# Reciprocals of the two late attention subunits taken over 64 rows and 512 columns on VectorE

## The edit

The products that turn the denominators and those that spread the reciprocals are gone, with the small reciprocal and the broadcast copy. VectorE takes the reciprocal of rows 64 to 127 of `osum` (64 equal rows of denominators, 512 columns) into SBUF rows 0 to 63 and multiplies by that. In the last subunit's part after the loop, the order of VectorE's work changes as well: the reciprocal comes ahead of the addition of piece 4, and the normalisation ahead of that of piece 5.

```diff
--- before.py
+++ after.py
@@ -124,8 +124,7 @@
         centred = osum[:, 0, :]
         last_kept = [pf[:, 0, 0:HALF // 2], pf[:, 0, HALF // 2:HALF]]
 
-        rect_wide = [core_raw[:, i * QT // 2:(i + 1) * QT // 2, :].rearrange("p a b -> p (a b)").rearrange(
-            "p (t n) -> p t n", t=QT) for i in range(2)]
+        late_rec = [core_raw[0:KD, i * QT:(i + 1) * QT, :].rearrange("p a b -> p (a b)") for i in range(2)]
         late_centred, onorm_late = wo_raw[:, 0:CT - 1, :], wo_raw[:, PAIRS - 1, :]
         yh = ph[:].rearrange("p a b -> p (a b)")[:, 0:PADH * PADW].rearrange("p (r w) -> p r w", w=PADW)
         yl = pl[:].rearrange("p a b -> p (a b)")[:, 0:PADH * PADW].rearrange("p (r w) -> p r w", w=PADW)
@@ -140,8 +139,6 @@
         kv_bank = st_bank[0:2]
         v_bank = ob[:, 0, :].rearrange("p (m n) -> p m n", n=KD)
         first_max_bank = [st_bank[2], st_bank[3], ob[:, 0, :]]
-        sums_bank = ob[:, 0, :].rearrange("p (t n) -> p t n", t=QT)
-        rec_bank = [ob[0:KD, 0, :], ob[0:KD, 1, :]]
         y_bank, z_bank = [ob[:, 0, :], ob[:, 1, :]], [*st_bank[0:2], ring[:, 0, :]]
         last_bank = [st_bank[2], st_bank[3], ob[:, 0, :], ob[:, 1, :]]
 
@@ -200,8 +197,7 @@
         av_made, o_kept = sem("av_made"), sem("o_kept")
         sums_turned, rec_done = sem("sums_turned"), sem("rec_done")
         rec_stored, rec_spread = sem("rec_stored"), sem("rec_spread")
-        late_sums, late_rec_wide, late_rec_spread, late_norm = (
-            sem(n) for n in ("late_sums", "late_rec_wide", "late_rec_spread", "late_norm"))
+        late_rec_done, late_norm = sem("late_rec_done"), sem("late_norm")
         o_norm, o_hi, o_lo = sem("o_norm"), sem("o_hi"), sem("o_lo")
         op_made, x1_done = sem("op_made"), sem("x1_done")
         y_zeroed = sem("y_zeroed")
@@ -881,22 +877,6 @@
             def late_bank(n):
                 return ring_bank(("partial", n)) if n < 6 else st_bank[n - 6]
 
-            def late_denominators(i):
-                pe.wait_ge(o_kept, BROKEN + i + 1)
-                if i == 1:
-                    pe.wait_ge(late_norm, 1)
-                for t in range(QT):
-                    mm = pe.matmul(sums_bank[:, t, 0:1], osum[:, i, t * P:(t + 1) * P], ident[:, KD:KD + 1],
-                                   start=True, stop=True)
-                mm.then_inc(late_sums, 1)
-
-            def late_reciprocals(i):
-                pe.wait_ge(late_rec_wide, i + 1)
-                for t in range(QT):
-                    mm = pe.matmul(rec_bank[i][:, t * P:(t + 1) * P], rect_wide[i][:, t, :], ident[:],
-                                   start=True, stop=True)
-                mm.then_inc(late_rec_spread, 1)
-
             for g in range(G + LAG):
                 s, k = g // STEPS, g % STEPS
                 ahead = ahead_tiles(s, k)
@@ -933,10 +913,6 @@
                     ring_bank_free(("partial", n))
                     pe.wait_ge(o_lo, PAIRS + 2)
                     project_out(n, ring_bank(("partial", n)), range(2))
-                if (s, k) == (SUBS - 1, 2):
-                    late_denominators(0)
-                if (s, k) == (SUBS - 1, 3):
-                    late_reciprocals(0)
                 if (s, k) == (SUBS, 0):
                     pe.wait_ge(o_lo, PAIRS + 3)
                     for n in (4, 5):
@@ -957,10 +933,8 @@
             pe.wait_ge(o_lo, UNITS)
             last_pair(4)
             last_pair(5)
-            late_denominators(1)
             pe.wait_ge(exp_hi, G)
             project_out(6, late_bank(6), range(2))
-            late_reciprocals(1)
             project_out(6, late_bank(6), range(2, PAIRS - 1))
             project_out(7, late_bank(7), range(1))
             group_mean(n2, 2, st_bank[2])
@@ -1171,17 +1145,18 @@
                 centred_low(n2, c)
 
             def late_reciprocal(i):
-                dve.wait_ge(late_sums, i + 1)
-                dve.reciprocal(rect[:, i, :], sums_bank[:, :, 0]).then_inc(rec_done, 1)
-                dve.wait_ge(rec_done, BROKEN + i + 1)
-                dve.tensor_copy(rect_wide[i], rect[:, i, :].rearrange("p (t n) -> p t n", n=1).to_broadcast([P, QT, KD])
-                                ).then_inc(late_rec_wide, 1)
+
+                dve.wait_ge(o_kept, BROKEN + i + 1)
+                if i == 0:
+
+                    dve.wait_ge(core_lo, len(CORE_WEIGHTS_AT))
+                dve.reciprocal(late_rec[i], osum[KD:P, i, :]).then_inc(late_rec_done, 1)
 
             def late_normalised(i):
-                dve.wait_ge(late_rec_spread, i + 1)
+                dve.wait_ge(late_rec_done, i + 1)
                 for a in range(2):
                     mm = dve.tensor_tensor(onorm_late[a * KD:(a + 1) * KD, i * BLK:(i + 1) * BLK],
-                                           osum[0:KD, i, a * BLK:(a + 1) * BLK], rec_bank[i][:, a * BLK:(a + 1) * BLK],
+                                           osum[0:KD, i, a * BLK:(a + 1) * BLK], late_rec[i][:, a * BLK:(a + 1) * BLK],
                                            ALU.mult)
                 mm.then_inc(late_norm, 1)
 
@@ -1252,13 +1227,13 @@
                 statistics(n2, n)
 
             late_banks = [ring_bank(("partial", 4)), ring_bank(("partial", 5)), st_bank[0], st_bank[1]]
+            late_reciprocal(1)
             add_attention(4)
-            late_reciprocal(1)
+            late_normalised(1)
             add_attention(5)
             late_statistics(4)
-            late_normalised(1)
+            late_low(1)
             late_statistics(5)
-            late_low(1)
             mean_sum(n2, 2)
             spreads(n2, 2, st_bank[2])
             add_attention(6)
```

## The program it belongs to

```python
def _L0_conv_ref(x, query_proj, key_proj, value_proj, out_proj):
    ...
    attn = jax.nn.softmax(jnp.einsum('bnhk,bmk->bnhm', q, k), axis=-1)
    v = jnp.einsum('bmd,dv->bmv', rx, value_proj)
    o = jnp.einsum('bnhm,bmv->bnhv', attn, v)
    result = jnp.einsum('bnhv,dhv->bnd', o, out_proj)
    return result.reshape(s)
...
x = x + _L0_conv_ref(_gn(x), L0_conv_query_proj, L0_conv_key_proj, L0_conv_value_proj, L0_conv_out_proj)
x = x + _L1_conv_ref(_gn(x), L1_conv_first_factor, L1_conv_core_tensor, L1_conv_last_factor, L1_conv_bias)
```

## Where the time went without the edit

| what | value |
|---|---|
| median of the runs | 294.22 us |
| the profiled execution: its time | 292.71 us |
| the profiled execution: span of the slowest core | 290.9 us |
| PE, DVE, ACT, POOL busy | 96%, 73%, 59%, 53% |
| chain that ended last, by engine | PE 87%, DVE 7%, DMA 3% |
| granted TensorE clock, 240 to 264 us | 1.00 |
| TensorE busy in 248 to 252 us, in 252 to 256 us | 3.73, 3.54 us of 4 |
| VectorE, mean: addition of a late piece (128x512) | 0.69 us |
| VectorE, mean: statistics of a piece (128x512) | 0.69 us |
| VectorE, mean: a half normalised (64x256), two per subunit | 0.41 us |
| VectorE, mean: low part of a late slot (128x256) | 0.42 us |
| VectorE, mean: 128x1 operation on SBUF (L1062) | 154 ns |
| VectorE, mean: reciprocal of 128x4 on SBUF (L1208) | 170 ns |

### Profiler output for the unedited kernel

One profiled execution on the slowest core, in us unless ns is written; L12 is line 12 of the kernel. 1 busy time (PEld: TensorE's weight loads), 2 busy tenths in 40 slices (PEclk: granted clock), 3 DMA queues, 4 the chain that ended last, 5 costly groups with the idle time before them and its releaser, 6 DMA issues.

```text
span 290.9 us, 3698 instructions; the slowest of 8 cores (288.2 to 290.9 us)
## 1 busy us (share of the span) xinstructions
PE 280.0 (96%) x1225; PEld 228.9 (79%) x1225; DVE 212.8 (73%) x345; ACT 170.3 (59%) x208; POOL 155.4 (53%) x136
## 2 busy tenths in 40 slices
PE   7799999999999999999999999999999999989994
PEld 5577877878888888888888878888888888767893
DVE  1887899898768868985995887578766959575053
ACT  1484576676857767776775767555544884124001
POOL 5394357776625575772866566284343798041001
PEclk9759999999999999999999999999999999999999
DMA  6990130022004005002310400220000000000034
GB/s 166 305 296 0 32 80 0 3 67 62 19 25 104 18 1 127 3 19 54 74 21 2 126 1 21 70 59 21 0 1 18 1 20 0 0 0 3 0 146 145
DMA packets 14371, 15.35 MB, mean 53 GB/s; under 512 B 7952, under 2 KB 8976, under 8 KB 14224
## 3 DMA queue, kind: packets, MB, share of 16 engines
q1 hardware_dynamic: 14080, 14.85, 19.3%
q10 hardware_dynamic: 272, 0.26, 0.3%
HBM read 7.41 MB, written 2.13 MB: 33 GB/s over the span
## 4 chain that ended last, share of the span: by engine, by line
PE 87%; DVE 7%; DMA 3%; issue 1%; ACT 1%; SPq 0%; DVEq 0%
PE ring L762 10%; PE st L773 10%; PE st L780 10%; PE ob L799 9%; PE ob L795 9%; PE ob L796 9%; PE ring L277 4%; PE ring L278 4%; PE ring L279 4%; DMA x<-x 2%; DVE pl L1031 2%; PE st L831 2%; DVE nmax L1106 1%; PE st L277 1%; PE st L1016 1%; PE st L278 1%
## 5 line engine op out<-in xcount | busy, mean ns | idle before, releaser
L506 POOL TENSOR_TENSOR pl<-pf,ph 128x512 fp32r<-128x512 f32 x64 | 84.9, 1330 | 71.4 <-ACT ph L638 69.3
L1106 DVE TENSOR_REDUCE nmax<-ring 128x1 f32<-128x512 f32 x120 | 80.0, 683 | 19.0 <-PE ring L762 17.6
L638 ACT ACTIVATE ph<-st 128x1024 fp32r<-128x1024 f32 x64 | 65.6, 1025 | 35.9 <-PE ob L799 35.9
L635 ACT ACTIVATE pf<-st 128x1024 f32<-128x1024 f32 x64 | 65.8, 1028 | 19.5 <-PE st L780 13.1
L1031 DVE TENSOR_TENSOR pl<-pf,ph 128x512 fp32r<-128x512 f32 x64 | 69.6, 1089 | 0.7 <-ACT ph L638 0.3
L773 PE MATMUL st<-qa,ka 128*128 128x512 f32 x128 | 51.0, 398 | 0.0
L780 PE MATMUL st<-qb,kb 65*128 65x512 f32 x128 | 50.9, 397 | 0.0
L799 PE MATMUL ob<-pl,v 128*128 128x512 f32 x128 | 50.4, 394 | 0.4 <-DVE pl L1031 0.4
L795 PE MATMUL ob<-ph,v 128*128 128x512 f32 x128 | 50.6, 395 | 0.0
L796 PE MATMUL ob<-ph,v 128*128 128x512 f32 x128 | 50.2, 392 | 0.0
L762 PE MATMUL ring<-ka,qa 128*128 128x512 f32 x120 | 48.8, 410 | 1.2 <-DVE nmax L1106 1.2
(11 more groups left out here) (198 smaller groups left out, 384.1 us busy)
## 6 DMA issues: line engine op xcount, KB each, us to landing
qa<-qs SPq DMA_DIRECT2D x28, 128.0 KB, 2.9
x<-x SPq DMA_DIRECT2D x4, 512.0 KB, 7.1
qb<-qs SPq DMA_DIRECT2D x14, 128.0 KB, 2.5
rbc<-bounce SPq DMA_DIRECT2D x14, 128.0 KB, 3.4
out<-x SPq DMA_DIRECT2D x7, 256.0 KB, 2.2
wo_raw<-out_w SPq DMA_DIRECT2D x1, 1024.0 KB, 15.8
pf<-query_w SPq DMA_DIRECT2D x1, 768.0 KB, 12.5
core_raw<-core_w SPq DMA_DIRECT2D x1, 576.0 KB, 13.7
```

Source lines behind the costliest of these rows:

```text
L506: pool.tensor_tensor(pl[:, g % 2, cols], pf[:, g % 2, cols], ph[:, g % 2, cols].bitcast(F32), ALU.subtract).then_inc(low_pool, 1)
L635: act.activation(pf[:, g % 2, :], scores, ACT.Exp).then_inc(exp_full, 1)
L638: act.activation(ph[:, g % 2, :], scores, ACT.Exp).then_inc(exp_hi, 1)
L1106: dve.tensor_reduce(nmax2[:, t, j:j + 1], ring_bank(item), AX.X, ALU.max, negate=True).then_inc(max_read, 1)
```

## Measured

Run time went up by 2.0%.

| | median us | ratio to the kernel before, 95% interval |
|---|---|---|
| before | 294.25 | |
| after | 299.63 | 1.0197 (1.0166 to 1.0227) |

The kernel became slower by 5.4 us, above the top of the predicted range (298.8). The ratio is of fast runs, so a slow one of the kernel before (322.41 us) is left out of it. The profiled execution of the changed kernel took 299.93 us, with a span of 298.1 us on its slowest core.

What follows compares the result with a forecast made beforehand. The kernel was taken as bound by TensorE around the change, handing over to VectorE at two points. The mean sum near 256.9 instead of 255.56 gave about +1.3 us in all; forecast 295.8 us, range 293.2 to 298.8.

Steps and rivals of the forecast that it cites:

- The price of the reciprocal: VectorE's reciprocal of 64x512 in each late subunit: 2.5 to 4.3 us for 512 columns, likeliest 3.4.
- the work goes by columns and not by rows: VectorE's wide reciprocals: their time was said to follow the 512 columns, not the number of rows.
- the first late projection starts about 0.5 us later: First late subunit: reciprocal delays two low parts and a split by 2.8 us, some 2 us coming back through GpSimd.
- A fall after an idle stretch: TensorE's granted clock falling after its wait in the second subunit; this or a slow reciprocal would add 1 to 3 us.
- the sum of 1.3 us: Whole change: about 1.3 us slower, with the mean sum near 256.9 instead of 255.56.
- The second subunit: Last output kept at about 249.3 instead of 249.1, then about 7.5 us of VectorE work, mean sum near 256.9.
- TensorE's idle time: Second late subunit: TensorE, 1.8 us freer, waits some 3 us for VectorE's mean sum.
- The removed products: Two groups of eight small TensorE products per late subunit, 0.79 and 1.03 us: about 3.6 us saved, 4.3 with gaps.
- The opposite outcome that was named: Reciprocal's excess is fixed cost, 512 columns take 0.7 us, part of the 4.3 us saving stays: about 292.0 us.

## Review

### Why the prediction was wrong

**The main cause.** The changed kernel is slower because one reciprocal of 64x512 keeps VectorE for 3.35 us, twice, ahead of work that TensorE waits for. On the slowest core TensorE stands still for 3.07 us and 3.91 us, and after each of these waits its granted clock is for some 3 us at the lower of its two levels (0.50, that is 1.2 instead of 2.4 GHz), with products 0.43 us apart instead of 0.23. With a copy of the same size in place of the reciprocals and nothing else touched the kernel took 291.59 us against 299.63; with the reciprocals kept and both waits filled with products whose results nobody uses it took 296.35. So the reciprocals' length costs 8.0 us, 3.3 of them by the clock's fall. The rest of the change, with the copy in the reciprocals' place, brings only 2.7 us against the kernel before (294.24).

**The price of the reciprocal: right.** It was worked out as 2.5 to 4.3 us, likeliest 3.4, from what 128x4 reciprocals take beyond their neighbours. It took 3.35 us, 6.3 ns for each column, where an addition of 128x512 has (0.69 - 0.15) / 508 = 1.1 ns. The Trainium skill, "VectorE: DVE Perf Modes", section "First, the fixed hardware budget", says that the reciprocal is an iterative divide with a repeat count of 8. In this case's trace a column of it costs 6 times a column of the addition; no run shows whether the repeat count is the reason. That the middle of the estimate came within 0.05 us is in part luck: it was read from excesses of 16 and 30 ns, and the 128x4 reciprocals on SBUF alone vary from 164 to 180 ns. That the work goes by columns and not by rows was said too; no run varied the rows, so that stays untested.

**The step that failed: "the first late projection starts about 0.5 us later".** It started 2.7 us later (253.25 against 248.75, less the 1.78 us by which the traced core of the changed kernel was later already ahead of the change). The half microsecond was followed along VectorE, and VectorE was in fact that quick: its split for the projection ended only 0.2 us later (250.71 against 248.70, with the same 1.78 us taken off). GpSimd had done most of its own work beside the reciprocal, and the three 128x512 operations behind it took 1.32, 0.68 and 0.68 us instead of 1.78, 1.76 and 1.77. But the first thing behind the reciprocal was a low part that TensorE needed 16 products earlier in its own order. It stood there for 3.07 us, and then had these 16 products to do before the projection, whether or not the split was ready: 3.76 us even at the full clock, with which the projection still came 1.2 us later than before (250.82 in the kernel with the waits filled, whose core was 0.86 us later), and 5.36 us at the clock it had. With only the first of the two late subunits changed the kernel took 297.04 us, so the first subunit alone cost 2.8 us. In that run the clock fell behind the wait on five of the eight cores and stayed up on three, at the same wait of 3.1 us. From the last product ahead of the removed ones to the variance product of the second group norm the three lost 1.0 us against the kernel before, the five 2.6 to 3.9 us.

**The larger term, put at nothing in the sum: the clock.** A fall after an idle stretch was named as something that might add 1 to 3 us, and only behind the second wait; it had no place in the sum of 1.3 us, and the forecast of 295.8 us is only 0.3 us above that sum. It came behind both, 1.6 us each: 5.36 - 3.76 us behind the first, 4.20 - 2.62 us behind the second. With the waits filled the granted clock was 1.00 where it had been 0.58. In the Trainium skill, "TensorE: Matmul & The Clock Gate", section "What's actually happening", the clock is set by how busy TensorE has been recently; by that rule unused products keep it up, and the run with the waits filled agrees, with a granted clock of 1.00 on all eight cores.

**The second subunit: its length nearly right, its start wrong.** The prediction had the last output kept 0.2 us later than before (249.3 instead of 249.1) and the mean sum at 256.9, 7.6 us behind it; the terms that it lists add up to 7.4. The output was kept at 254.05, which is 252.27 without the 1.78 us, so 3.1 us later than before: it is the result of TensorE's 16 products, which were late for the reason above, 1.6 us of it by the clock. Not even the half microsecond of the first subunit had been carried over here. From there the mean sum took 7.14 us (254.05 to 261.19), and it came 3.85 us late instead of 1.3. TensorE's idle time was put at some 3 us and was 3.91. The removed products were put at 3.6 us, 4.3 with their gaps; between the starts of their neighbours in the kernel before they took 0.81, 1.11, 0.81 and 1.12 us more than the usual 0.23, 3.9 in all, but the sum used only the 1.8 us of one subunit.

**The failures in the sum.** The mean sum 3.85 us late and 1.6 us of slow products behind it are the 5.4 us, against the 1.3 forecast. Of the 4.1 us between them 3.2 are the clock, 1.6 in each subunit. The other 0.9 are the late start of the second subunit that is not the clock's, 1.4 more than foreseen, less 0.5 because VectorE's chain from there was shorter than foreseen. The opposite outcome that was named, about 292.0 us if the reciprocal took 0.7 us, is close to what the copy showed (291.59 us, with copies of 0.72 and 0.42 us): the condition was false, its price about right.

### What to carry to other kernels

When an operation is put into an in-order engine's queue, take the first thing behind it that another engine waits for, and follow that engine from there: the delay there is not undone when the last operation of the chain comes out in time. A wait of 3 us on TensorE has to be priced with the slow products that may follow it; here they more than doubled it (1.1 us of delay and 1.6 us of clock for each of the two waits on the core that was traced as the slowest). The metric is the slowest of eight cores, so one core that keeps its clock behind the same wait does not help. Before a small reciprocal is made a wide one, set a small one against its neighbours of the same size: here an excess of 4 to 7 ns for each of four columns (the price of a cheap column, about 1 ns, comes on top) bracketed the 3.35 us that 512 columns took.

### What the runs showed that had not been expected

- The clock's fall does not come at a fixed place behind a wait, and need not come at all. Behind the same first wait of 3.1 us the next 16 products took 3.78 us on one core of the changed kernel, 5.36 to 5.39 us on six and 6.43 us on one. With only the first subunit changed they took 3.76 to 3.80 us on three cores, 5.35 to 5.38 us on three, and 6.43 and 6.61 us on two; the runs of that kernel lie 3.2 us apart (295.57 to 298.80 us), those of the changed kernel 1.2 us. On its slowest core, after 3.07 us, the changed kernel's products were 0.43 us apart from the first one's successor on (248.47, 248.89); with only the first subunit changed, and a wait of 3.06 us, three more starts came 0.23 to 0.24 us apart (247.95, 248.19, 248.42) before they were 0.43 apart. What decides that was not looked into.
- The same 64x512 reciprocal took 3.35 us both times, beside a busy GpSimd and beside an idle one. A 64x512 copy in its place took 0.72 us beside GpSimd and 0.42 us alone, and GpSimd's 128x512 operations took 1.26 to 1.30 us beside the reciprocal, where they took 1.72 to 1.74 us beside VectorE's two-operand ones in the kernel before. A long VectorE operation of this kind left GpSimd undisturbed here.
